# Causal attention: where the probabilities are normalised and when they are transposed

### What does this kernel compute?

```python
q = (x @ Wq + bq).reshape(b, t, h, e)
k = (x @ Wk + bk).reshape(b, t, h, e)
v = (x @ Wv + bv).reshape(b, t, h, e)
scores = jnp.einsum('bihe,bjhe->bhij', q, k) / jnp.sqrt(jnp.asarray(e, jnp.float32))
scores = jnp.where(j >= i, -jnp.inf, scores)
scores = jnp.where(i == 0, 0.0, scores)
att = jax.nn.softmax(scores, axis=-1)
att = jnp.where(i == 0, 0.0, att)
out = jnp.einsum('bhij,bjhe->bihe', att, v).reshape(b, t, h * e)
h = h + out @ Wu + bu
```

### What does the change do?

GpSimd multiplies the probabilities by the inverse sums, which VectorE now makes in two small instructions (reciprocal, times `later`). The transposes of sample t move to the end of TensorE's step t; the copy of the transposed probabilities of t-1 and the attend matmuls of t-1 stand in step t, and the copy of the attended output of t-2 too. The q and k copies of step 1 move from ScalarE to VectorE. The layer norm's start is split over steps 0 and 1, and its root on GpSimd stands in step 2.

```diff
@@ -1335,11 +1342,11 @@
         outT = p.sb("outT", [P, 2, HPAIRS, CG, TOK])
         uT = p.sb("uT", [P, CG, TOK])
         s = p.sems(LN_SEMS + "warm scaled bvT_psum bvT const_psum bu_row bias biased x_psum xT qk_psum v_psum scores "
-                   "masked nmax exp recip norm prT_psum prT o_psum outT uT_psum uT u_psum half_added added")
+                   "masked nmax exp recip inverse norm prT_psum prT o_psum outT uT_psum uT u_psum half_added added")
         qk_kept = [p.sem(f"qk_kept{b}") for b in range(CG)]
         v_kept = [p.sem(f"v_kept{m}") for m in range(2)]
         QK_AHEAD = CG + 2
-        QK_ON_VECTOR = (0, 2)
+        QK_ON_VECTOR = (0, 1, 2)
         EARLY = 5
 
         def run(eng, step):
@@ -1382,8 +1389,17 @@
             def _(pool):
                 nc.gpsimd.memset(ln.minus_half[:], -0.5).then_inc(s.half_set, 1)
                 pool.wait_ge(s.half_set, 1)
-                with pool.Fori(0, CGROUPS) as g:
-                    layer_norm_root(pool, nc, g, ln, s)
+
+                def step(n, slot, b):
+                    t = CG * n + b
+                    if there(t):
+                        e = b % 2
+                        pool.wait_ge(s.inverse, t + 1)
+                        nc.gpsimd.tensor_tensor(pr[:, e], pr[:, e], spread(tot[:, e], 2, TOK), ALU.mult).then_inc(s.norm, 1)
+                    if there(CG * (n + 3)) and b == 2:
+                        layer_norm_root(pool, nc, n + 3, ln, s)
+
+                run(pool, step)
 
             @block.vector
             def _(dve):
@@ -1406,9 +1422,7 @@
                         dve.wait_ge(s.exp, t + 1)
                         nc.vector.reciprocal(tot[:, e], tot[:, e]).then_inc(s.recip, 1)
                         dve.wait_ge(s.recip, t + 1)
-                        nc.vector.scalar_tensor_tensor(out=pr[:, e], in0=pr[:, e], scalar=later[:, 0:1],
-                                                       in1=spread(tot[:, e], 2, TOK), op0=ALU.mult, op1=ALU.mult)\
-                            .then_inc(s.norm, 1)
+                        nc.vector.tensor_scalar(tot[:, e], tot[:, e], later[:, 0:1], None, ALU.mult).then_inc(s.inverse, 1)
                     if there(CG * (n + 2)) and b == 2:
                         dve.wait_ge(s.x_psum, n + 3)
                         dve.wait_ge(s.v_psum, count(2 * (n + 1)))
@@ -1436,8 +1450,10 @@
                         nc.vector.tensor_tensor(hg, hg, uv[:, :, 0, :], ALU.add).then_inc(s.half_added, 1)
                         dve.wait_ge(s.half_added, n)
                         nc.vector.tensor_tensor(hg, hg, uv[:, :, 1, :], ALU.add).then_inc(s.added, 1)
+                    if there(CG * (n + 3)) and b == 0:
+                        layer_norm_centre(dve, nc, n + 3, h[:, bass.ds(CG * (n + 3), CG), :], ln, s)
                     if there(CG * (n + 3)) and b == 1:
-                        layer_norm_start(dve, nc, n + 3, h[:, bass.ds(CG * (n + 3), CG), :], ln, s)
+                        layer_norm_variance(dve, nc, n + 3, ln, s)
                     if there(CG * (n + 3)) and b == 3:
                         dve.wait_ge(s.x_psum, n + 3)
                         layer_norm_end(dve, nc, n + 3, ln, s)
@@ -1461,10 +1477,10 @@
 
                 def step(n, slot, b):
                     t = CG * n + b
-                    if there(t - 1):
-                        oslot, ob = (slot, b - 1) if b else (1 - slot, CG - 1)
-                        act.wait_ge(s.o_psum, t)
-                        act.wait_ge(s.uT_psum, count(n - 1 if b else n - 2))
+                    if there(t - 2):
+                        oslot, ob = (slot, b - 2) if b > 1 else (1 - slot, b + 2)
+                        act.wait_ge(s.o_psum, t - 1)
+                        act.wait_ge(s.uT_psum, count(n - 1 if b > 1 else n - 2))
                         nc.scalar.activation(outT[:, oslot, :, ob, :], PS[:, 6, :].rearrange("p (a t) -> p a t", t=TOK),
                                              ACT.Copy).then_inc(s.outT, 1)
                     if there(CG * n) and b % 2 == 0:
@@ -1475,9 +1491,9 @@
                         act.wait_ge(s.prT_psum, count(t))
                         act.wait_ge(s.norm, count(t))
                         exponentials(t, b, range(0, EARLY))
-                    if there(t):
-                        act.wait_ge(s.prT_psum, t + 1)
-                        act.wait_ge(s.o_psum, t)
+                    if there(t - 1):
+                        act.wait_ge(s.prT_psum, t)
+                        act.wait_ge(s.o_psum, count(t - 1))
                         nc.scalar.activation(prT[:], PS[:, 4:6, :].rearrange("p a (h t) -> p (a h) t", t=TOK),
                                              ACT.Copy).then_inc(s.prT, 1)
                     if there(t + QK_AHEAD) and b not in QK_ON_VECTOR:
@@ -1516,13 +1532,6 @@
                                                       q[rows, kslot, hp, kb % 2, kb // 2, :],
                                                       k[rows, kslot, hp, kb % 2, kb // 2, :], start=True, stop=True)
                         mm.then_inc(s.scores, 1)
-                    if there(t):
-                        pe.wait_ge(s.norm, t + 1)
-                        pe.wait_ge(s.prT, t)
-                        for c in range(HEADS):
-                            mm = nc.tensor.transpose(PS[:, 4 + c // 4, (c % 4) * TOK:(c % 4 + 1) * TOK], pr[:, b % 2, c, :],
-                                                     ident[:])
-                        mm.then_inc(s.prT_psum, 1)
                     if there(t + QK_AHEAD):
                         group, kslot, hp = qk_at(n, slot, b)
                         pe.wait_ge(s.xT, group + 1)
@@ -1561,15 +1570,16 @@
                         for m in range(CG):
                             mm = nc.tensor.transpose(PS[:, 7, m * TOK:(m + 1) * TOK], uT[:, m, :], ident[:])
                         mm.then_inc(s.u_psum, 1)
-                    if there(t):
-                        pe.wait_ge(s.prT, t + 1)
-                        if b % 2 == 0:
-                            pe.wait_ge(v_kept[b // 2], n + 1)
-                        pe.wait_ge(s.outT, t)
+                    if there(t - 1):
+                        vslot, vb = (slot, b - 1) if b else (1 - slot, CG - 1)
+                        pe.wait_ge(s.prT, t)
+                        if vb % 2 == 0:
+                            pe.wait_ge(v_kept[vb // 2], n + 1)
+                        pe.wait_ge(s.outT, count(t - 1))
                         for c in range(HEADS):
                             hp, a = c // 2, c % 2
                             mm = nc.tensor.matmul(PS[64 * a:64 * a + 64, 6, hp * TOK:(hp + 1) * TOK],
-                                                  v[:, slot, b, c * D:(c + 1) * D], prT[:, HEAD_ORDER.index(c), :],
+                                                  v[:, vslot, vb, c * D:(c + 1) * D], prT[:, HEAD_ORDER.index(c), :],
                                                   start=True, stop=True)
                         mm.then_inc(s.o_psum, 1)
                     if b % 2 and there(CG * (n if b == 1 else n + 1)):
@@ -1582,6 +1592,13 @@
                             mm = nc.tensor.matmul(PS[:, a, :], xT[rows, slot if b == 1 else 1 - slot, m, :], wv[rows, :],
                                                   start=True, stop=True)
                         mm.then_inc(s.v_psum, 1)
+                    if there(t):
+                        pe.wait_ge(s.norm, t + 1)
+                        pe.wait_ge(s.prT, t)
+                        for c in range(HEADS):
+                            mm = nc.tensor.transpose(PS[:, 4 + c // 4, (c % 4) * TOK:(c % 4 + 1) * TOK], pr[:, b % 2, c, :],
+                                                     ident[:])
+                        mm.then_inc(s.prT_psum, 1)
 
                 run(pe, step)
         p.end()
```

More of the change, by code:

```diff
@@ L78, in layer_norm_start, with layer_norm_centre @@
 def layer_norm_start(dve, nc, n, src, b, s):
+    layer_norm_centre(dve, nc, n, src, b, s)
+    layer_norm_variance(dve, nc, n, b, s)
+def layer_norm_centre(dve, nc, n, src, b, s):
     nc.vector.tensor_reduce(b.sum[:], src, AX.X, ALU.add).then_inc(s.ln_sum, 1)
@@ L83, in layer_norm_start, with layer_norm_variance @@
                                    op0=ALU.mult, op1=ALU.add).then_inc(s.ln_centred, 1)
+def layer_norm_variance(dve, nc, n, b, s):
     dve.wait_ge(s.ln_centred, n + 1)
```

### Where does the old version spend its time?

One profiled execution on the slowest core, in us unless ns is written; L12 is line 12 of the kernel. 1 busy time (PEld: TensorE's weight loads), 2 busy tenths in 40 slices (PEclk: granted clock), 3 DMA queues, 4 the chain that ended last, 5 costly groups with the idle time before them and its releaser, 6 DMA issues. The chain is left out here.

```text
span 5775.1 us, 133469 instructions
## 1 busy us (share of the span) xinstructions
PE 5407.0 (94%) x50178; PEld 2233.0 (39%) x50198; DVE 5254.0 (91%) x8814; ACT 5091.8 (88%) x7327; POOL 161.4 (3%) x162
## 2 busy tenths in 40 slices
PE   7969999999999999999999999999999679989878
PEld 3433333333333333333333333333333456666533
DVE  5869999999999999999999999999999669999877
ACT  2559999999999999999999999999999459999844
POOL 0100000000000000000000000000000210000020
PEclk9979999999999999999999999999999889999989
DMA  8912222222222222222222222222222100000000
GB/s 142 151 37 68 73 72 68 68 69 75 68 65 68 76 68 68 68 77 68 67 68 77 68 68 68 76 68 68 68 69 74 50 1 1 0 0 0 1 12 19
DMA packets 402341, 342.67 MB, mean 59 GB/s; under 512 B 64722, under 2 KB 373970, under 8 KB 383954
## 3 DMA queue, kind: packets, MB, share of 16 engines
q1 hardware_dynamic: 401746, 334.44, 23.0%
HBM read 181.14 MB, written 153.11 MB: 58 GB/s over the span
## 5 line engine op out<-in xcount | busy, mean ns | idle before, releaser
L972 ACT ACTIVATE l_tiles<-l_qs,l_nxh 128x1024 f32<-128x1024 f32 x3712 | 3897.3, 1138 | 112.8 <-PE banks L1002 90.0
L1002 PE MATMUL banks<-l_tiles,l_window 128*32 128x512 f32 x32768 | 3599.5, 594 | 55.7 <-DVE l_tiles L932 33.5
L932 DVE TENSOR_SCALAR l_tiles<-l_qs,l_xT 128x1024 f32<-128x1024 f32 x4480 | 3085.1, 745 | 79.3 <-PE banks L1002 78.6
L1002 PEld LDWEIGHTS banks<-l_tiles,l_window 128*32 128x32 f32 x32768 | 1022.0, 110 | 2488.1 <-issue 2184.4
L1458 ACT ACTIVATE ca_pr<-ca_sc,ca_nmax 128x128 f32<-128x128 f32 x1024 | 397.5, 398 | 4.7 <-DVE ca_nmax L1428 4.7
L855 DVE SCALAR_TENSOR_TENSOR banks<-banks,l_xterm,l_terms 128x128 f32<-128x128 f32 x768 | 222.7, 351 | 2.6 <-PE banks L1002 2.6
L873 DVE TENSOR_TENSOR l_a<-l_a,l_den 128x512 f32<-128x512 f32 x256 | 175.6, 686 | 44.6 <-issue 44.6
L1458 ACT ACTIVATION_READ_ACCUMULATOR ca_pr<-ca_sc,ca_nmax 128x1 f32 x1024 | 203.1, 198 | 0.0
L1523 PE MATMUL banks<-caw_ident,ca_pr 128*128 128x128 f32 x1024 | 139.9, 280 | 61.3 <-DVE ca_pr L1409 61.3
L879 DVE STREAM_TRANSPOSE l_aT<-l_a 128x512 f32<-128x512 f32 x256 | 180.3, 704 | 0.1
L862 DVE TENSOR_REDUCE l_den<-l_a 128x4 f32<-128x516 f32 x256 | 174.9, 683 | 4.1 <-ACT l_a L949 4.1
(11 more groups left out here) (269 smaller groups left out, 4263.8 us busy)
## 6 DMA issues: line engine op xcount, KB each, us to landing
l_bounce<-l_a SPq DMA_DIRECT2D x1024, 64.0 KB, 2.1
l_eT<-l_bounce SPq DMA_DIRECT2D x256, 256.0 KB, 3.2
l_by_query<-l_aT SPq DMA_DIRECT2D x1024, 64.0 KB, 2.4
l_aS<-l_by_query SPq DMA_DIRECT2D x64, 1024.0 KB, 4.8
tok_taps<-tok_bounce SPq DMA_DIRECT2D x96, 128.0 KB, 7.3
tok_xin<-in_x_rows_dram SPq DMA_DIRECT2D x64, 128.0 KB, 4.9
l_xT<-l_x SPq DMA_DIRECT2D x128, 64.0 KB, 4.0
tok_bounce<-tok_h SPq DMA_DIRECT2D x16, 257.0 KB, 3.6
```

Of the source, the lines that this page charges most:

```text
L932: nc.vector.tensor_scalar(tiles[:, m, c, :], qs[:, j, :], xT[:, j, 0, key:key + 1], 0.0, ALU.subtract, ALU.max).then_inc(s.tile_vector, 1)
L972: nc.scalar.activation(tiles[:, m, c, :], qs[:, j, :], ACT.Abs, scale=0.5, bias=nxh[:, j, key:key + 1]).then_inc(s.tile_scalar, 1)
L1002: mm = nc.tensor.matmul(PS[32 * c:32 * c + 32, bank % 2, :], window[:, hh, BANK_QUADS - 1 - kq:BANK_QUADS - 1 - kq + 32], tiles[:, m, :, h ...
```

### How long did it take before?

| what | value |
|---|---|
| time, median of 3 runs | 5778.03 us (5777.06 to 5782.53) |
| profiled execution, time / span | 5776.87 / 5775.1 us |
| the stage: first and last exponential start | 4714.4 and 5473.7 us |
| 5000 to 5100 us, PE / VectorE / ScalarE / GpSimd busy | 90.58 / 92.93 / 94.17 / 4.03 us, granted clock 1.00 |
| 4900 to 5300 us: exponentials | 538, eight to a sample |
| 4900 to 5300 us: TensorE (matmuls) idle for the normalised probabilities / for their copy | 30.8 / 8.5 us |
| 4900 to 5300 us: ScalarE idle for the attend matmuls | 20.1 us |
| scores of one sample, 16 matmuls (L1515) | 1.06 to 1.16 us |
| q and k projections of a step, 8 matmuls (L1538) | 1.13 us |
| output projection of a group, 8 matmuls (L1555) | 1.94 us |
| reciprocal of the row sums, 128x8 (L1407) | 201 ns |
| multiplication by it on VectorE, 128x1024 (L1409) | 1285 ns |

### What did the forecast say?

A new chain of waits between transposes, plus VectorE's late work, was to bound: 5.5 + 7.1 + 6.1 + 6.3 = 25.0 us per group against 23.8, times 32 groups 38 us more: 5815 us, range 5778 to 5848.

### What happened to the run time?

Run time went up by 0.51%.

The changed kernel takes 5808.97 us (median of 5 runs, 5806.69 to 5810.83) against 5778.03 us for the kernel before in the same session (5776.55 to 5783.16). The ratio is 1.0051, 95% interval 1.004 to 1.0062: 31 us slower. The forecast was 5815 us.

A forecast was written before the change was run, and what follows sets the result against it.

The forecast's parts named there:

- step 1: Group's second sample step: mask waits for scores until 2.3 us, VectorE then takes 3.8, v adds 1.0: 7.1 us, the worst.
- step 2: Group's third sample step: held by TensorE's own list of work with the output projection, 6.1 us.
- sum of busy times: Bound by engine loads alone, set aside: TensorE would hold a group of four samples at about 21.5 us.
- The ring: Wait chain between transposes: five exponentials, copy, attend; 5.2 to 5.3 us, in odd steps v adds 1.0.
- step 3: Group's last sample step: transposes, exponentials, copy, attend and v, with ScalarE's q and k copies too; 6.2 to 6.4 us.
- Step 0: Group's first sample step: starts late behind ScalarE's copies, 5.5 us.
- The rival named: ScalarE runs ahead and TensorE's order hides the copies: about 22.4 us per group, 5733 us; chance of faster 0.14.

### Why was the prediction right, and what in it was off?

**The main cause.** The kernel is 31 us slower because the q and k copies of step 1 moved from ScalarE to VectorE. With these copies alone put back on ScalarE, and all else as changed, the kernel took 5779.03 us, the time of before (ratio 0.9997, 0.9987 to 1.0006). With them moved alone in the kernel before it took 5804.47 us, 23 us slower. In the changed kernel the v projection of step 1 waits 0.86 us for the k copy, and step 1 takes 7.21 us on average against 6.23 before: 32 x 0.98 = 31 us. Against the kernel with the copies put back, the wait is worth 32 x (7.14 - 6.33) = 26 us at full clock; the few groups in which TensorE then ran at a lower clock add some 4 us. The other parts of the change together come to nothing, which does not say that each is free: one of them, the multiplication on GpSimd, is a gain in the new order (below).

**Engine loads did not decide.** The prediction set aside the sum of busy times, by which a group would take 21.5 us and the kernel be faster, and added up the waits instead. That held: between 4900 and 5300 us VectorE's busy time fell from 372 to 308 us and ScalarE's from 375 to 349, and the kernel was slower. For a group of four samples that is 22.2 to 19.1 us and 22.4 to 21.6 us, so that VectorE won 3.1 us (forecast 2.6) and ScalarE 0.8 (forecast 1.2).

**The ring.** The prediction added up a ring, a closed chain of waits: transposes, five exponentials, copy of the transposed probabilities, attend, in odd steps v, and transposes again, 5.2 to 5.3 us and 6.2 to 6.4. The trace shows 6.39 us in step 3. Two runs show that it binds steps 1 and 3: with no exponential ahead of the copy of the transposed probabilities, step 3 fell to 5.65 us; with step 1's copies on ScalarE and three exponentials ahead in place of five, steps 1 and 3 lost 0.75 and 0.73 us and the kernel ended at 5743.03 us, against 5779.03 with five. Step 0 took 5.43 us against a forecast of 5.5 "behind ScalarE's copies", and there the exponentials do start late behind the copies of the attended output and of v; but it took 5.44 us with no exponential ahead of the copy and 5.37 with three, so taking exponentials out of the ring does not shorten it. The ring does not make the changed kernel slower than before, since with step 1's copies put back it takes the time of before with the ring in it.

**Step 1.** Forecast: the mask starts 2.3 us after the transposes, VectorE's mask, maximum and two copies take 3.8 us, and v adds 1.0: 7.1 us. Measured: mask at 2.23 us (5041.23 to 5043.46), v at 6.08, 7.14 us where the clock is whole. The stated reason, that the scores come late behind the transposes, is only part of it: the mask waited 0.47 us for them where v waited 0.86 for the k copy, with the copies back on ScalarE the late scores are still there and the step takes 6.33 us, and in the old order, where the scores are not late, the moved copies still cost 0.80 us in step 1.

**GpSimd.** Forecast 2.4 us a sample, fitting in the step; it took 1.90 us, and between 4900 and 5300 us no engine is shown to wait for its product. With the multiplication back on VectorE alone the changed kernel took 5854.65 us, so this part is a gain of 46 us in the new order: 16 us of it is a shorter wait for the k copy (0.51 us in step 1), and the greater part of the rest a granted clock that fell less often. The Trainium skill, SBUF — State Buffer, section "Who interferes with whom", says that a VectorE instruction with two SBUF inputs contends with a GpSimd instruction that reads SBUF, and that one with a single SBUF input does not. The trace agrees for the second half: the mask add, with one input in PSUM, runs beside GpSimd's multiplication at 5043.46 and averages 1225 ns (1219 before). For the first half the changed kernel has no case: between 4800 and 5400 us no VectorE instruction with two SBUF inputs ran beside the multiplication.

**The term that was mis-sized.** Step 2, "held by TensorE's own list with the output projection", was put at 6.1 us and took 5.72 (5.79 on average). That it is TensorE's own list is right: no wait stands in it. But the output projection, whose row says 1.94 us, holds TensorE for 1.77 us (5051.35 to 5053.12), as the rows of matmuls overlap, and the trace of the kernel before already showed 5.92 us for step 2. The four steps differ from the forecast by -0.07, +0.11, -0.31 and +0.09 us, and the group of before was 23.89 us and not 23.8: together -0.27 us, and 32 x 0.27 = 9 us, where 38 us forecast and 31 measured lie 7 apart. That the total came so near is in part luck: the 31 us hold some 4 us of lower clock that the forecast did not have in its sum.

**The rival named.** The prediction's rival was that ScalarE runs ahead and TensorE's order hides the copies, with 22.4 us per group and 5733 us. That did not happen: TensorE waited 41.7 of 400 us for the copies of the transposed probabilities, 8.5 before. A time near it needed two further edits: with two exponentials taken out of the ring and the copies back on ScalarE, 22.75 us per group and 5743 us were measured.

### What carries over to other kernels?

When all engines are nearly full, add up the closed chain of waits from one instruction to its next turn before the loads: moving a producer to the end of an engine's step can close a ring that idles every engine. What stands between two links of such a ring on a third engine (here five exponentials) is part of it, and its place can be worth more than an engine's load: two exponentials fewer there gave 36 us, with no work taken away. And offload to an engine by the step in which it has room, not by its average: VectorE had been relieved by 3.1 of some 22 us per group and still had no room in step 1.

### What did the runs show of the hardware that was not expected?

After a wait of TensorE the granted clock fell now and then. In the changed kernel, in one group, TensorE idled 0.71 us for the copy of the transposed probabilities and 0.86 us for the k copy, and then, from 5021 us on, v took 1.96 us in place of 1.13 and the transposes 1.89 in place of 1.09. The rows show 5 us of this group, 5 us of the next, and 1 us of the first (clock behind the busy times):

```profile
5020.00:5025.00 5.00, 4.14 (x20) 2.25 (x18) 2.63 (x8) 1.90 (x5) 2.61 (x2) 0.66 0.00 0
5045.00:5050.00 5.00, 3.78 (x38) 2.62 (x40) 3.84 (x9) 3.54 (x12) 1.30 (x1) 1.00 0.00 0
...
5022.00:5023.00 1.00, 1.00 (x5) 0.11 (x2) 0.27 (x2) 0.00 (x0) 0.61 (x1) 0.50 0.00 0
```

The granted clock of 0.66 is a mean of full speed (2.4 GHz) and half (1.2 GHz): in the microseconds from 5022 to 5024 it is 0.50, before 5021 and from 5025 on 1.00. One group later the same two waits, of the same length, left the clock at 1.00. The Trainium skill, TensorE: Matmul & The Clock Gate, section "Part 1: The HAM clock gate (the "warmup" mystery)", says that a clock gate passes only part of the clock's pulses, how many being set by a monitor of how busy the engine has been. The trace agrees in that both slow batches follow idle time, but no run here tells why one group is hit and the next is not. The length of the wait alone does not decide: with the multiplication on VectorE, where TensorE waits up to 1.4 us before v, 13 of 23 groups were hit and the clock of the stretch was 0.96; with no exponential ahead of the copy of the transposed probabilities, where it waits up to 1.7 us there, 2 of 25 were. In the changed kernel it was 2 of 24 groups between 4800 and 5400 us, and the means of steps 1 and 2 stand 0.07 us each above their medians, so this costs it some 32 x 0.14 = 4.5 us, an estimate; with the multiplication on VectorE it is some 28 us by the same count.
